# Second attention: some of the products that feed the row maxima are issued twice

## The edit

The function that makes the list now also returns a set of MAX products. By the modelled times it adds up the streaming time of everything listed within 1.7 us on either side of a MAX product; where that sum is under 0.7 of 3.4 us, the product is in the set. For a product in the set, TensorE issues the same matmul twice in a row into the same bank. The second one starts the accumulation anew and overwrites the first. The mask on the diagonal, the semaphores and the other engines' programs are unchanged.

```diff
-    return [item for _, item in sorted(timed, key=lambda x: x[0])]
+    timed.sort(key=lambda x: x[0])
+    return [item for _, item in timed], lonely_maxima1(timed)
+
+
+def lonely_maxima1(timed):
+    window, least, clock = 3.4, 0.7, 2400.0
+
+    def streams(item):
+        if item[0] == "MAX":
+            return max_keys1(*item[3:]) / clock
+        if item[0] in ("S", "PV"):
+            return (2 if item[0] == "S" else 4) * (QB - first_col(*STEPS1[item[1]][2:])) / clock
+        return 0.0
+
+    lonely = set()
+    for at, item in timed:
+        if item[0] == "MAX" and sum(streams(other) for t, other in timed if abs(t - at) < window / 2) < least * window:
+            lonely.add(item)
+    return lonely
...
-    order = attention1_order()
+    order, lonely = attention1_order()
...
+                    if step in lonely:
+                        nc.tensor.matmul(bank[:, 0:keys], q_stack[r, g % 2, pair, qt * P:(qt + 1) * P],
+                                         k_stack[r, g % 2, pair, kb * QB:kb * QB + keys], start=True, stop=True)
                     last = nc.tensor.matmul(bank[:, 0:keys], q_stack[r, g % 2, pair, qt * P:(qt + 1) * P],
                                             k_stack[r, g % 2, pair, kb * QB:kb * QB + keys], start=True, stop=not diagonal)
```

## The computation

```python
def _L1_attn_ref(x, Wq, Wk, Wv, Wo, bo):
    B, S, D = (4, 256, 256)
    H = 16
    HD = D // H
    b, s, _ = x.shape                      # here 1, 2048, 256
    q = (x @ Wq).reshape(b, s, H, HD).transpose(0, 2, 1, 3)
    k = (x @ Wk).reshape(b, s, H, HD).transpose(0, 2, 1, 3)
    v = (x @ Wv).reshape(b, s, H, HD).transpose(0, 2, 1, 3)
    scores = jnp.einsum('bhqd,bhkd->bhqk', q, k)
    causal = jnp.tril(jnp.ones((s, s), dtype=bool))
    scores = jnp.where(causal, scores, -jnp.inf)
    scale = 1.0 / np.sqrt(HD).astype(np.float32)
    attn = jax.nn.softmax(scores * scale, axis=-1)
    ctx = jnp.einsum('bhqk,bhkd->bqhd', attn, v).reshape(b, s, D)
    return ctx @ Wo + bo
```

## Where the time went without the edit

| | before |
|---|---|
| time, median of 3 runs | 2826.88 us (2822.09 to 2827.82) |
| the profiled execution | 2824.43 us, span 2822.7 us |
| PE busy over the span | 2579.4 us (91%) |
| VectorE (DVE) busy | 2019.1 us (72%) |
| ScalarE (ACT) busy | 1555.6 us (55%) |
| MAX products (L1593) | 640, 190.4 us on PE |
| reductions of them (L1669) | 640, 349.0 us on DVE |
| exponentials (L1650) | 320, 268.1 us on ACT |
| TensorE clock, mean of the run | 0.935 of full |

### Its profile

One profiled execution on the slowest core, in us unless ns is written; L12 is line 12 of the kernel. 1 busy time (PEld: TensorE's weight loads), 2 busy tenths in 40 slices (PEclk: granted clock), 3 DMA queues, 4 the chain that ended last, 5 costly groups with the idle time before them and its releaser, 6 DMA issues. The chain is left out here.

```text
span 2822.7 us, 57360 instructions
## 1 busy us (share of the span) xinstructions
PE 2579.4 (91%) x20200; PEld 1649.8 (58%) x20200; DVE 2019.1 (72%) x3770; ACT 1555.6 (55%) x2791; POOL 1077.7 (38%) x1013
## 2 busy tenths in 40 slices
PE   6899999999999999999949999778988898899999
PEld 6577677776777777677735556642222223466665
DVE  5767787677786867777766998547777774775544
ACT  3466666666675666666735666323556466543322
POOL 1345545455554545545626887310010002420000
PEclk7999999999999999999968999876889799999999
DMA  3000000000000000000000000020000000332211
GB/s 105 10 2 7 12 7 11 8 1 12 7 11 8 11 3 7 12 7 11 2 28 21 16 24 1 20 105 1 2 23 24 1 1 24 118 117 68 64 64 50
DMA packets 33472, 72.29 MB, mean 26 GB/s; under 512 B 7257, under 2 KB 11481, under 8 KB 33177
## 3 DMA queue, kind: packets, MB, share of 16 engines
q1 hardware_dynamic: 31960, 67.66, 7.3%
q0 software_dynamic: 1216, 0.79, 0.1%
HBM read 61.55 MB, written 6.68 MB: 24 GB/s over the span
## 5 line engine op out<-in xcount | busy, mean ns | idle before, releaser
L539 POOL TENSOR_TENSOR a_p_lo<-a_p,a_p_hi 128x512 f16<-128x512 f32 (+3 forms) x640 | 650.2, 1023 | 657.7 <-ACT a_p_hi L693 654.6
L768 DVE TENSOR_TENSOR a_s<-a_ps_s,a_neg_rows 128x512 f32<-128x512 f32 (+3 forms) x640 | 386.8, 605 | 150.1 <-PE a_ps_s L613 100.4
L692 ACT ACTIVATE a_p<-a_s 128x512 f32<-128x512 f32 (+3 forms) x640 | 359.9, 562 | 210.1 <-DVE a_s L768 209.3
L1669 DVE TENSOR_REDUCE a_partial<-a_ps_m 128x1 f32<-128x512 f32 (+3 forms) x640 | 349.0, 604 | 103.2 <-PE a_ps_m L1593 61.9
L626 PE MATMUL a_ps_z<-a_v_hi,a_p_hi 128*128 128x129 f16 x2176 | 398.6, 221 | 3.4 <-DVE a_zn L778 3.4
L628 PE MATMUL a_ps_z<-a_v_hi,a_p_lo 128*128 128x129 f16 x2176 | 397.3, 220 | 0.0
L627 PE MATMUL a_ps_z<-a_v_lo,a_p_hi 128*128 128x128 f16 x2176 | 396.7, 219 | 0.0
L1650 ACT ACTIVATE a_p<-a_ps_s 128x1024 f32<-128x1024 f32 (+3 forms) x320 | 268.1, 894 | 222.7 <-PE a_ps_s L1620 221.7
L742 DVE TENSOR_REDUCE a_partial<-a_ps_aux 128x1 f32<-128x512 f32 (+3 forms) x640 | 361.0, 601 | 0.0
L693 ACT ACTIVATE a_p_hi<-a_s 128x512 f16<-128x512 f32 (+3 forms) x640 | 354.0, 553 | 0.0
L626 PEld LDWEIGHTS a_ps_z<-a_v_hi,a_p_hi 128*128 128x128 f16 x2176 | 212.5, 98 | 52.7 <-issue 17.5
(11 more groups left out here) (354 smaller groups left out, 6046.6 us busy)
## 6 DMA issues: line engine op xcount, KB each, us to landing
w_stage<-in_f_chunks SPq DMA_DIRECT2D x25, 384.0 KB, 3.3
f_cw<-cw SPq DMA_DIRECT2D x32, 256.0 KB, 3.2
wa_stage_odd<-in_w_odd SPq DMA_DIRECT2D x10, 640.0 KB, 3.9
w_stage<-in_f_experts SPq DMA_DIRECT2D x8, 512.0 KB, 3.6
f_cw<-cw SPq DMA_DIRECT2D x16, 224.0 KB, 3.0
wa_stage_even<-in_w_even SPq DMA_DIRECT2D x9, 384.0 KB, 3.0
set_wmod<-in_wmod SPq DMA_DIRECT2D x2, 1536.0 KB, 9.1
f_cw<-cw SPq DMA_DIRECT2D x16, 192.0 KB, 2.8
```

The costliest lines, as they stand in the source:

```text
L539: nc.gpsimd.tensor_tensor(p_lo[:, u % PR, c:QB], p32[:, u % EB, c:QB], p_hi[:, u % PR, c:QB], ALU.subtract).then_inc(p_lo_ready, 1)
L692: nc.scalar.activation(p32[:, u % EB, c:QB], s32[:, u % SR, c:QB], ACT.Exp, scale=scale)
L768: nc.vector.tensor_tensor(s32[:, u % SR, c:QB], ps_s[:, u % SB, c:QB], neg_rows[:, h % 2, qb * QB + c:(qb + 1) * QB], ALU.add).then_inc(s_ ...
L1669: nc.vector.tensor_reduce(partial[:, h % 2, h // 2, qt % TPB, kb:kb + 1], ps_m[:, place[step] % AB, 0:max_keys1(qt, kb)], AX_X, ALU.max).t ...
```

## On the chip

Slower: a run takes 1.0% more time than it did.

The changed kernel takes 2854.9 us (median of 4 runs, 2848.1 to 2857.49) against 2825.92 us before (median of 4 runs, 2822.09 to 2827.82): a ratio of 1.0101, 95% interval 1.008 to 1.0122. It is slower by about 29 us, where 20 us less was forecast. The profiled execution has a span of 2855.7 us.

A forecast was written before the change was run, and what follows sets the result against it. VectorE was taken to bound runs of MAX products, and a full TensorE at half clock the S and PV after them. Two thirds of an estimated 30 us loss, 20 us, would return: 2807 us, range 2788 to 2834.

The forecast's parts named there:

- TensorE mostly keeps its clock: In runs of MAX products alone: TensorE, occupied about twice as much, mostly keeps full clock, as equally full S and PV stretches did.
- It adds a second product where VectorE sets the pace: The change removes nothing; its second products go where VectorE sets the pace, busy 9.64 of 10 us in a MAX run.
- The second product fits into the wait: In MAX runs: a second product, 0.21 us at full clock, fits the wait within a step of about 0.60 us.
- 30 us are lost to half clock, 20 us come back: Some ten 10 us windows between 1,910 and 2,300 us lose 3 to 4 us each; two thirds of 30 us return.
- The prediction's way to a slower kernel: Over about 100 us of MAX runs, doubled products exceed 0.8 us at half clock, costing some 30 us: 2857 us; slower 0.14.

## Review

### Why the prediction was wrong

**The main cause.** The added products brought TensorE no clock, and the columns they stream cost time that it did not have. The kernel went from 2825.92 to 2854.9 us (ratio 1.0101), its second attention from 502.3 to 533.3 us, with 50 us more busy time of TensorE and a mean granted clock of 0.80 instead of 0.82. That it is the columns is shown by cutting the 312 added products to 64 columns each: with all the instructions and weight loads left in, the kernel took 2829.46 us, a ratio of 1.0008 (0.9998 to 1.0018). How much of the loss is the streaming itself, and how much the half clock that grew with it (an estimated 213 us of the stage instead of 181, from its lengths and mean clocks), was not separated.

**"TensorE mostly keeps its clock": the step that failed.** The prediction expected that in a run (a stretch of the products for the row maxima alone, without score products S and value products PV) a TensorE occupied twice as much would keep the full clock. I inferred it from stretches with S and PV that were as busy and showed 1.00. The doubled products work 48 of the array's 128 rows; S works 49 rows in each half, PV all 128. In one run followed through, the clock fell 2.5 us after the run began, and then TensorE was busy 12.7 of 13 us with doubled products and their masks at 0.50 without getting it back. S and PV then restarted at half clock for 16 us, as before, and VectorE and ScalarE did the same work in them (8.0 and 8.2 us, against 7.9 and 8.2). With the added product over all 128 rows the stage's mean clock was 0.91, and the clock stayed at 1.00 for the first 13 of the 23 us of the same run. Those products also start further apart and leave no wait, so the number of rows is not separated from these, and why the clock fell with 48 rows stays open. And they only held the clock: where the stage began at half clock, they did not bring it back in 20 us (1,890 to 1,910 us, TensorE busy throughout, 0.50). Part 1 of the Trainium skill's page "TensorE: Matmul & The Clock Gate" says that the granted clock follows how busy TensorE has recently been. A TensorE that the profile shows as busy at 0.50 for 13 us shows that the busy time of the profile is not that measure.

**"It adds a second product where VectorE sets the pace": only partly so.** Of the 312 added products, 196 stand in the long runs, of seven or more; 116 stand among S and PV, where TensorE was busy 9.05 of 10 us at full clock already in the stretch that the prediction itself read. I priced all of them as if they were in runs. With the 116 alone the kernel took 2841.09 us (ratio 1.004), with the 196 alone 2833.11 us (1.0018).

**"The second product fits into the wait" for the row reduction: right in the run that was followed.** A pair started every 0.60 us, at half clock too, because neighbouring heads use different halves of the rows and overlap. The run grew from 15.8 to 16.5 us.

**"30 us are lost to half clock, 20 us come back": the first was never measured as a whole, the second did not happen.** The 30 us were some ten stretches of 10 us in which S and PV meet a TensorE at half clock. With the added products over all 128 rows and in the long runs only, the 16 us behind a run held 20.5 us of VectorE's and ScalarE's work instead of 16.1. But the run had grown from 16 to 22 us, and nine blocks in the middle of the stage took 288.6 us at a mean clock of 0.94 against 283.2 us at 0.86. What the clock gave back was spent on holding it. That kernel as a whole took 2848.76 us against 2827.18 (ratio 1.0075), and 23 of the 28 us that its stage lost lie in the first two blocks, where TensorE began at half clock and a pair took 1.08 us.

**The prediction's way to a slower kernel** (the clock falls all the same, and a doubled product then needs over 0.8 us instead of 0.60) named nearly the right time, 2857 us, by luck, with half the mechanism: the clock did fall, but a pair of 48-row products took 0.60 us at half clock. More than 0.8 us it took only with the added product over all rows, 1.08 us at 512 columns and 0.87 us at 256.

**What stays open.** The 196 added products in the long runs cost 0.18% alone and the 116 others 0.40% alone, but both together 1.0%. In the profiled executions the stage grew by 6.5, 16.9 and 31.0 us, and the excess lies in the first two blocks, where TensorE stayed at half clock longer with both than with either (mean clock 0.55 against 0.65 and 0.61; 86.7 us against 77.7 us). Why the clock came back sooner with either alone was not tried, and each kernel's clock is read from one profiled execution. Whether some cheaper filler would hold the clock at a profit is open too.

### What to carry to other kernels

Filler for TensorE's clock is paid for in streaming time at once, and its return is uncertain: before adding it, count how many of the fillers fall where the engine really waits, and price the rest at full length, and at half clock where the engine begins there: with the filler over all rows 23 of 28 us were lost in such a place. A busy TensorE in the profile is no evidence that the clock will hold; look for a stretch of the trace with the same kind of product, rows and all, that kept it. A cheap way to learn what filler costs apart from its instructions is to cut it to a few columns, as done here.

### What the runs showed of the hardware

- Two products over 48 rows in different halves of the array overlap: at half clock the starts alternate at 0.40 and 0.20 us, 0.60 us for two products of 512 columns. A 48-row product behind one over all 128 rows does not: 0.32 us from start to start at full clock, 0.54 us at half.
- TensorE busy 12.7 of 13 us with doubled 48-row products and their 64-row masks stayed at 0.50; with S and PV behind them it ran 16 us at 0.50, busy 15.4 of them, before 1.00 was granted. Pairs of a 128-row and a 48-row product kept 1.00 for 13 us of a run that began at it, and left 0.50 as it was through 20 busy us.
- 312 extra products with their weight loads, 64 columns each, cost nothing that stood clear of the noise (ratio 1.0008, 0.9998 to 1.0018).
